# Pacing the last weight loads by landings instead of by free slots

## The edit

From the first piece of the second block of down on (`p > FT + block_end_of_first`, 13 pieces, 14,336 words or 7.34 MB), SyncE has one more wait ahead of each load. `paced_by(p)` walks back from p and adds up pieces, p itself among them, while their sum is at most 3,072 words (1.5 MB); the load of p is issued when the piece behind which that walk stops has landed. All other waits stay, and no size, order or instruction of another engine changes. By the sizes above, the first paced piece (1,536 words, behind one of 2,048) waits for the landing of the piece right ahead of it; the next five of 1,536 words wait for the piece two ahead, as the last of that size does.

```diff
+AHEAD = 3072
...
+    block_end_of_first = max(i for i, piece in enumerate(DOWN) if piece[0] == 0)
...
+    def paced_by(p):
+
+        words, q = piece_words(p), p - 1
+        while words + piece_words(q) <= AHEAD:
+            words += piece_words(q)
+            q -= 1
+        return q
...
                 elif slot < CTX_SLOTS:
 
                     sp.wait_ge(q_ready, 2 * slot + 2)
+                if p > FT + block_end_of_first:
+                    sp.wait_ge(piece_in[paced_by(p)], 16)
                 sp.dma_start(stage[:, slot, 0:piece_words(p)], piece_source(p)).then_inc(piece_in[p], 16)
```

## The program it belongs to

```python
x = x + tanh(g_xattn[0]) * matmul(fake_quant(layernorm(x)), fake_quant(ctx_4096))
# ffn on layernorm(x); gate_t, up_t: [3584, 1024] int32, down_t: [1024, 3584] int32
gate_out = x_flat @ (gate_t * gate_s[:, None]).T
up_out   = x_flat @ (up_t * up_s[:, None]).T
hidden   = silu(gate_out) * up_out
out_flat = hidden @ (down_t * down_s[:, None]).T
x = x + tanh(g_ffn[0]) * out_flat
```

## Baseline

| | |
|---|---|
| time, median of 3 runs | 157.81 us (157.32 to 159.28) |
| the profiled execution | 157.82 us, span of its slowest core 156.0 us |
| spans of the 8 cores | 153.4 to 156.0 us |
| busy: TensorE, VectorE, ScalarE | 60%, 57%, 51% of the span |
| loads' queue, share of 16 DMA engines | 94.6% |
| HBM traffic of the core | 316 GB/s over the span |
| chain that ended last | DMA 69%, TensorE 16%, VectorE 5%, ScalarE 5% |

### One profiled run, no edit

The page is one execution under the profiler, slowest core; times in us unless marked ns, Lnnn a source line. Parts: engine busy times, 40 slices in busy tenths (PEclk is TensorE's granted clock), DMA queues, the critical chain, the costliest instruction groups (busy, mean ns, idle before and its releaser), DMA issues.

```text
span 156.0 us, 2008 instructions; the slowest of 8 cores (153.4 to 156.0 us)
## 1 busy us (share of the span) xinstructions
PE 93.7 (60%) x673; PEld 62.6 (40%) x673; DVE 88.3 (57%) x203; ACT 78.9 (51%) x113; POOL 5.0 (3%) x12
## 2 busy tenths in 40 slices
PE   0000399207999998756567555575666567567663
PEld 0000234005688886544355434463422122223343
DVE  0485899789779957637465365553853413321261
ACT  3056998428057856635454355544744524232451
POOL 2000020000000000000000000000000000300020
PEclk9999999975599999999999999999999999999999
DMA  3999999999999999999999999999999999999960
GB/s 110 249 292 313 345 347 342 321 321 357 332 336 361 330 334 347 332 344 351 330 344 317 328 357 311 307 321 361 321 365 334 342 364 338 334 354 304 324 229 23
DMA packets 8075, 49.44 MB, mean 317 GB/s; under 512 B 897, under 2 KB 1409, under 8 KB 3074
## 3 DMA queue, kind: packets, MB, share of 16 engines
q1 hardware_dynamic: 8066, 49.32, 94.6%
HBM read 48.80 MB, written 0.52 MB: 316 GB/s over the span
## 4 chain that ended last, share of the span: by engine, by line
DMA 69%; PE 16%; DVE 5%; ACT 5%; issue 3%; SPq 1%; DVEq 0%
DMA stage<-in_gate_up 32%; DMA stage<-in_down 29%; DMA stage<-in_ctx 8%; PE ps L291 6%; PE ps L262 6%; ACT w L339 3%; PE ps L314 2%; PE ps L272 1%; DVE x_row L569 1%; DVE stats L422 1%; ACT a_q L354 1%; ACT aT L359 1%; DVE w L467 1%; PE ps L251 1%; ACT y_parts L375 0%
## 5 line engine op out<-in xcount | busy, mean ns | idle before, releaser
L339 ACT CAST w<-stage 128x1024 f16<-128x1024 int32 (+6 forms) x48 | 44.7, 936 | 46.3 <-DMA stage<-in_down 23.4
L291 PE MATMUL ps<-xT,w 128*128 128x256 f16 x448 | 54.5, 281 | 20.5 <-ACT w L339 19.7
L467 DVE CAST w<-stage 128x1024 f16<-128x1024 int32 (+6 forms) x48 | 30.4, 636 | 50.3 <-DMA stage<-in_down 25.7
L291 PEld LDWEIGHTS ps<-xT,w 128*128 128x128 f16 x448 | 43.8, 101 | 31.1 <-issue 12.8
L314 PE MATMUL ps<-w,hid 128*128 128x512 f16 (+1 forms) x112 | 23.6, 354 | 13.1 <-ACT w L339 13.1
L314 PEld LDWEIGHTS ps<-w,hid 128*128 128x128 f16 x112 | 9.8, 98 | 26.8 <-ACT w L339 18.2
L394 ACT ACTIVATE silu<-gate,gs_eff 128x128 f32<-128x128 f32 x28 | 9.7, 393 | 7.6 <-DVE gate L480 7.5
L323 ACT ACTIVATE stage<-stage,x_row,der 128x1024 f32<-128x1024 f32 x8 | 9.5, 1233 | 5.0 <-DMA stage<-in_ctx 5.0
L251 PE MATMUL ps<-ident,a_q 128*128 128x128 f16 x8 | 1.0, 305 | 17.0 <-ACT a_q L354 17.0
L480 DVE TENSOR_REDUCE gate<-ps 128x256 f32<-128x512 f32 x14 | 9.6, 685 | 1.4 <-PE ps L291 1.4
L480 DVE TENSOR_REDUCE up<-ps 128x256 f32<-128x512 f32 x14 | 9.6, 684 | 0.9 <-PE ps L291 0.6
(11 more groups left out here) (69 smaller groups left out, 41.0 us busy)
## 6 DMA issues: line engine op xcount, KB each, us to landing
stage<-in_gate_up SPq DMA_DIRECT2D x28, 1024.0 KB, 24.2
stage<-in_down SPq DMA_DIRECT2D x7, 1024.0 KB, 26.4
stage<-in_down SPq DMA_DIRECT2D x7, 768.0 KB, 23.6
stage<-in_ctx SPq DMA_DIRECT2D x4, 1024.0 KB, 13.8
stage<-in_down SPq DMA_DIRECT2D x2, 384.0 KB, 19.3
x_row<-in_x SPq DMA_DIRECT2D x1, 543.5 KB, 5.0
stage<-in_down SPq DMA_DIRECT2D x1, 512.0 KB, 19.1
stage<-in_down SPq DMA_DIRECT2D x1, 256.0 KB, 15.5
```

The lines of the kernel that those rows point to most:

```text
L291: mm = pe.matmul(ps[:, bank + a, j * 2 * P:(j + 1) * 2 * P], weights[:, a, k, :], xT[:, k, :, :].rearrange("p m c -> p (m c)"), start=(k = ...
L339: nc.scalar.copy(w16[:, p % RING, 0:half], stage[:, (p + CTX_SLOTS) % STAGE, 0:half]).then_inc(act_cast, 1)
L467: V.tensor_copy(w16[:, p % RING, half:words], stage[:, (p + CTX_SLOTS) % STAGE, half:words]).then_inc(dve_cast, 1)
```

## Forecast, written ahead of the run

The prediction took the kernel to be bound by its loads where the change acts. It summed 157.8 + 2 (restart of the emptied queue) + 2 (pacing of seven loads) = 161.8 us, range 158.8 to 165.0.

## Measured

Slower: a run takes 7.0% more time than it did.

The changed kernel takes 168.9 us (median of 6 runs, 168.26 to 170.67) against 157.88 us (6 runs): a ratio of 1.070, 95% interval 1.066 to 1.074, so about 11 us slower. The forecast was 161.8 us with a range from 158.8 to 165.0.

A forecast was written before the change was run, and what follows sets the result against it.

The forecast's parts named there:

- the loads bound this stretch: From 120 to 140 us the DMA engines are busy 1.01 and 0.99 of the time, at 351 and 337 GB/s.
- shorter queueing by itself is harmless: Of the 23.6 us from a 768 KB load's issue to landing, almost all is queueing; only keeping DMA engines fed matters.
- finds an empty queue: Near 129.8 us the first paced load is issued only when the first block's last piece has landed; the queue empties once.
- the direction: Whole kernel: slower by over 2% had chance 0.63, within 2% 0.33, faster by over 2% 0.04.
- First term: At the first paced load, restarting the emptied queue costs 2 us on the path to the end.
- the small last pieces lose nothing: At the end of the paced loads, the small last pieces were to add no time.
- second term: Behind the first paced load, about 0.3 us lost on each of seven 768 KB loads, 2 us in all.
- TensorE slack: Where the change acts, TensorE has slack, as do the casts; no time was added for it.
- The strongest way to the other side: Queue refills in about 1.5 us, two loads suffice, faster rates recover part of the gap; kernel ends at 159 us.

## Review

### Why the prediction was right in direction and wrong in size

The forecast added 2 us for the wait that empties the queue and 2 us for the pacing behind it to the time before, 161.8 us in all; the changed kernel took 168.9 us.

**The main cause: the change turns a bandwidth-bound stream into a row of round trips.** With an allowance of 1.5 MB, the load about to be issued included, most loads are issued when one load of 768 KB is left in flight. That one's bytes last 2.3 us at 340 GB/s, while a restart costs about 3 us on top of a load's bytes, and in a deep queue the 16 DMA engines finish one load 2 to 5 us apart. The chain that ended last had five loads one behind the other, of 5.52, 6.27, 6.12, 5.77 and 6.05 us, 29.7 in all, where the same pieces had taken 20.2 us; that is 9.5 of the 11 us, and most of the rest is the last 44 matmuls, 2.2 us longer at a lower clock. With the allowance at 2.25 MB and every wait kept, the kernel took 161.1 us against 157.6; at 3 MB it took 158.85 against 158.30 us, no difference that the runs can tell. So it is not the waits as such that cost; the missing bytes in flight do.

**Right:** that the loads bound this stretch, that shorter queueing by itself is harmless (23.6 us from issue to landing could fall to 9.2 without loss), that the first load with the new wait (the first paced load) finds an empty queue, and the direction.

**First term mis-sized: 2 us for the one wait that empties the queue.** With that wait alone the kernel was 4.7 us slower (162.4 us); within the changed kernel it made the first paced load 3.4 us late. The 2 us came from two small stores: one of 64 KB alone in the queue (1.5 us) and one of 192 KB (2.7 us), which was not alone, as it was issued at 150.7 us and loads landed until 152.2. A 768 KB load after an empty queue landed 5.2 us after the piece ahead (median of the cores), 3 us more than its bytes. And the whole queue does not stop at the last landing: the first of the 16 engines is done 2 to 5 us before. By bytes, the run with that wait alone moved 1.6 MB less by 136 us on its slowest core, 4.7 us of stream. The landings before the change did show the unevenness, and the prediction used it only as a reason for 0.3 us per load.

**The step that failed outright: "the small last pieces lose nothing".** The allowance is counted in words, so at a change of piece size the number of loads in flight changes. The load of 1,024 words waits for the one two ahead, and between them is only 384 KB, 1.2 us of bytes: the queue nearly runs empty a second time. With that wait alone the kernel was 4.3 us slower (161.9 us): the load landed 2.6 us late, and the last 44 matmuls took 4.28 instead of 2.63 us. Within the changed kernel that load is 2.6 us late by this wait too.

**The pacing in between, second term mis-sized,** was forecast at 2 us (0.3 us on each of seven loads). From the landing of the first paced load to that of the last of its size it took 4.0 us more than before. The runs with single waits do not add up to the whole: the two waits that empty the queue cost 4.7 and 4.3 us alone, and the pacing without them 6.8 us (164.4 us), as its chain was again five round trips, of 4.81 to 6.49 us. That makes 15.8 us against 11.0. That a wait costs less once the engines have been brought into step by an emptied queue would explain it, but no run tested that.

**A term that was not in the sum: TensorE's clock.** The prediction gave TensorE slack. On the slowest core it stood still for 3.8 us until the late load was there; the granted clock was then 0.50 (1.2 GHz) instead of 1.00 (2.4 GHz), and the last 44 matmuls took 4.88 instead of 2.63 us, at the very end of the chain. With otherwise useless matmuls in that idle time the clock stayed up, they took 2.64 us, and the changed kernel took 167.55 instead of 168.9 us (9.2 instead of 11.0 us above the kernel before on the same chip). The Trainium skill, TensorE: Matmul & The Clock Gate, section "Part 1: The HAM clock gate (the "warmup" mystery)", says that the clock follows how busy the array has lately been; that run agrees.

**The strongest way to the other side**, a queue that refills in 1.5 us with two loads enough for all engines and a later catch-up, did not come on the cores that set the time: the first data packet alone came 1.1 us (median) after the landing and 2.5 us on three of the eight cores, packets then took 0.50 us at first and 0.24 later. With the first wait alone, the rate behind the gap was 301 to 318 GB/s on the slowest core, no higher than before. On three other cores it was 375 to 406 GB/s for 4 us, and their spans are 2.9 to 4.2 us shorter than the slowest core's: the catch-up exists, but only on some cores.

Three things stay open. What the restart's 3 us consist of was not taken apart beyond the packet times above. Why the first packet comes 1.0 us after the landing on some cores and 2.5 us on others is not known, though with the first wait alone the three late ones were the slowest. And why the engines drift 2 to 5 us apart in a deep queue was not tried.

### What to carry to other kernels

Before limiting how many loads are in flight, compare what is left in flight at the moment of the wait (not the allowance, which counts the load about to be issued) with restart plus spread of the DMA engines, here about 3 us plus 2 to 5. With 2.3 us of bytes left at seven of the 13 waits, and none and 1.2 us at two, the change cost 11 us. With 3.1 and 2.3 us left at the first two and 3.5 us or more later, it cost 3.4 us. With 4.6 us left at one and 5.4 or more at all others, it cost nothing that the runs can tell. Where between these the limit lies was not tried. Count it piece by piece, at the start of the pacing and where sizes change, since one wait that empties the queue cost over 4 us here. Look along the chain for loads that wait on loads: their round trips add up one by one, and each idle stretch of TensorE just ahead of the end can also cost clock.

### What was not expected of the hardware

- One wait that empties the queue made the kernel 4.7 us slower, twice the 2.3 us that the bytes of the load behind it take at 340 GB/s.
- After such a wait the first data packet came 1.0 to 1.2 us after the landing on five cores and 2.5 to 2.7 us on three, in the trace of the change and in that of the wait alone, and not on the same cores.
- The 16 DMA engines finish the same load 2.1 to 5.1 us apart when the queue is deep. Behind an emptied queue the spread is smaller: 0.4 to 1.4 us for the first paced load.
- On the slowest core the lost time is not made up: with the first wait alone its stream goes on at 301 to 318 GB/s for the next 16 us. Three other cores ran at 375 to 406 GB/s for 4 us.
- After 3.8 us without matmuls the last 44 took 4.88 us instead of 2.63, at a granted clock of 0.50. Filling that stretch with matmuls took 1.4 to 1.8 us off the kernel's time.
